# A decoder layer on one core: the first turnings of the feed-forward input stand in the last steps of the cross attention, and the first expert's weights are split beside the last shared chunk

**Trace summary.** One profiled execution on the slowest core, in us unless ns is written; L12 is line 12 of the kernel. 1 busy time (PEld: TensorE's weight loads), 2 busy tenths in 40 slices (PEclk: granted clock), 3 DMA queues, 4 the chain that ended last, 5 costly groups with the idle time before them and its releaser, 6 DMA issues.

```text
span 921.7 us, 16936 instructions
## 1 busy us (share of the span) xinstructions
PE 842.6 (91%) x5970; PEld 535.3 (58%) x5971; DVE 532.7 (58%) x852; ACT 479.6 (52%) x1223; POOL 308.5 (33%) x734
## 2 busy tenths in 40 slices
PE   3999999999999988699999999988789969999995
PEld 2544444444444336455574655654678858888884
DVE  5648778877887302545556555562345746666661
ACT  1322466776677762266536446441226246676762
POOL 7350223422342220975535445450003400000077
PEclk9999999999999977799999999998899989999998
DMA  8632410221120007500000000000000565687134
GB/s 233 217 104 91 163 46 28 70 71 45 30 70 4 3 1 250 173 1 2 1 1 1 1 1 1 2 1 1 1 1 35 199 230 183 228 278 264 50 104 154
DMA packets 50025, 76.87 MB, mean 83 GB/s; under 512 B 6752, under 2 KB 36512, under 8 KB 49952
## 3 DMA queue, kind: packets, MB, share of 16 engines
q1 hardware_dynamic: 36384, 58.99, 19.6%
q10 hardware_dynamic: 12032, 12.72, 4.1%
q0 software_dynamic: 1536, 4.20, 1.4%
HBM read 52.95 MB, written 22.68 MB: 82 GB/s over the span
## 4 chain that ended last, share of the span: by engine, by line
PE 73%; ACT 9%; DVE 6%; POOL 5%; issue 3%; DMA 1%; SPq 1%; ACTq 0%; DVEq 0%; POOLq 0%
PE ps L961 64%; ACT probs L768 4%; PE ps L1228 3%; POOL xn_all L680 2%; PE ps L968 2%; ACT px L821 2%; POOL expert_rows_in L671 1%; POOL x_all L687 1%; PE ps L1057 1%; PE ps L1399 1%; DVE nmx L1582 1%; DVE nmax L1514 1%; DVE stats L1443 1%; ACT osb L773 1%; DMA x_all<-x_dram 1%
## 5 line engine op out<-in xcount | busy, mean ns | idle before, releaser
L1514 DVE TENSOR_REDUCE nmax<-ps 128x2 f32<-128x1024 f32 (+1 forms) x192 | 178.2, 955 | 53.6 <-PE ps L961 49.8
L768 ACT ACTIVATE probs<-ps 128x512 f32<-128x512 f32 (+3 forms) x384 | 167.9, 490 | 76.4 <-PE ps L961 73.8
L821 ACT ACTIVATE px<-ps,nmx 128x154 f32<-128x154 f32 x256 | 96.2, 388 | 94.5 <-DVE nmx L1582 94.5
L610 POOL TENSOR_SCALAR_AFFINE_SELECT probs<-probs 128x128 f32<-128x128 f32 x256 | 73.2, 294 | 201.3 <-ACT probs L768 197.6
L651 POOL TENSOR_SCALAR px<-px,rsx 128x128 f32<-128x128 f32 x256 | 91.4, 378 | 112.4 <-DVE rsx L1598 112.1
L961 PE MATMUL ps<-probs,vp 128*32 128x256 f32 (+3 forms) x1536 | 105.9, 349 | 4.3 <-ACT osb L773 3.0
L1773 DVE TENSOR_TENSOR wgu_l<-wgu,wgu_h 128x2048 fp32r<-128x2048 f32 x31 | 71.1, 2292 | 64.2 <-ACT wgu_h L885 64.2
L961 PE MATMUL ps<-qst,kst 50*128 50x512 f32 (+3 forms) x384 | 86.8, 448 | 8.1 <-ACT probs L768 5.8
L961 PEld LDWEIGHTS ps<-qst,kst 50*128 50x128 f32 x384 | 36.6, 186 | 72.0 <-ACT probs L768 65.3
L680 POOL DMA_INDIRECT xn_all<-expert_rows_out,pos x16 | 22.9, 1432 | 157.0 <-DMA expert_rows_out<-yo 152.4
L885 ACT CAST wgu_h<-wgu 128x2048 fp32r x31 | 59.1, 1906 | 30.5 <-issue 25.0
(11 more groups left out here) (208 smaller groups left out, 1505.3 us busy)
## 6 DMA issues: line engine op xcount, KB each, us to landing
wgu<-wgu_dram SPq DMA_DIRECT2D x16, 1024.0 KB, 5.6
wdn<-wdn_dram SPq DMA_DIRECT2D x16, 512.0 KB, 6.7
qk_parts<-qp SPq DMA_DIRECT2D x8, 512.0 KB, 4.9
qst<-qk_parts SPq DMA_DIRECT2D x32, 128.0 KB, 2.6
kst<-qk_parts SPq DMA_DIRECT2D x32, 128.0 KB, 2.7
qk_parts<-qp ACTq DMA_DIRECT2D x8, 512.0 KB, 4.3
expert_rows_in<-zeros SPq DMA_DIRECT2D x31, 128.0 KB, 3.6
expert_rows_out<-yo ACTq DMA_DIRECT2D x31, 128.0 KB, 1.9
```

Of the source, the lines that this page charges most:

```text
L610: pool.affine_select(out=t, in_=t, compare_op=ALU.is_ge, fill=0.0, base=0, pattern=[[1, P]], channel_multiplier=-1).then_inc(cut_ready, 1)
L768: act.activation(probs[:, v % P_SLOTS, 0:n], ps[:, 4 + v % S_SLOTS, 0:n], ACT.Exp, scale=SELF_SCALE).then_inc(p_ready, 1)
L821: ins = act.activation(px[:, s, i, 0:SK], ps[:, bank + i % 2, i // 2 * SK:i // 2 * SK + SK], ACT.Exp, bias=nmx[:, s, i:i + 1], accum_out=s ...
L1514: dve.tensor_reduce(dst, ps[:, slot:slot + 2, 0:n], AX.X, ALU.max, negate=True).then_inc(m_taken, 1)
```

**Starting point.**

| | before |
|---|---|
| runs | 924.09, 931.54 and 939.71 us, median 931.54 |
| profiled execution | 923.52 us, span 921.7 us |
| mean granted TensorE clock | 0.965 of full |
| PE (matmul) busy | 842.6 us (91%) |
| DVE (VectorE) busy | 532.7 us (58%) |
| ACT (ScalarE) busy | 479.6 us (52%) |
| POOL (GpSimd) busy | 308.5 us (33%) |
| chain that ended last | PE 73%, ACT 9%, DVE 6%, POOL 5%, issue 3% |

**Task.**

```python
def layer(x, ctx):                       # x (2, 1024, 256), ctx (2, 154, 192), all float32
    x = x + causal_self_attention(layernorm(x), 16 heads of 16)
    x = x + cross_attention(layernorm(x), ctx, 16 heads of 64)      # 154 keys, ends in @ w_o + b_o
    return x + ffn(layernorm(x))

def _L0_ffn_ref(hidden_states, w_router, gate_up_proj, down_proj, w_gate, w_up, w_down):
    x = hidden_states.reshape(-1, h)                                 # 2048 tokens x 256
    logits = x @ w_router.T                                          # 16 experts, top 1
    _, top_idx = jax.lax.top_k(logits, TOP_K)
    mask = jax.nn.one_hot(top_idx, E, dtype=logits.dtype).sum(axis=1)
    scores = jax.nn.sigmoid(logits) * mask
    masked_inputs = scores.T[:, :, None] * x[None, :, :]
    gate_up = jnp.einsum('eth,ehf->etf', masked_inputs, gate_up_proj)  # 256 -> 2 x 512
    gate, up = jnp.split(gate_up, 2, axis=-1)
    expert_out = jnp.einsum('etf,efh->eth', up * jax.nn.silu(gate), down_proj)
    shared = jax.nn.silu(x @ w_gate.T) * (x @ w_up.T) @ w_down.T     # every token
    return shared + expert_out.sum(axis=0)
```

**Patch.**

- TensorE turns chunks 0 and 1 of the feed-forward input in the first two steps after the last scores of the cross attention, ahead of the transposes of the last probabilities, into PSUM banks 0 and 1, and 4 and 5 (`TURN_BANK`). ScalarE and VectorE take their high and low parts in the same steps. Before, both turnings came after the last output block.
- VectorE gives the starting credits of the shared expert (`hs_ready`, `us_taken`, `ds_taken`, `gs_silu`) ahead of the statistics and the scaling of the last chunk, not behind them.
- SyncE says that the first expert's weights are there (`w_here`) as soon as they and the scattered rows have come, ahead of the loads of the other four, not behind those loads and the tables.
- TensorE turns the rows of the first routed tile inside shared chunk 3, and waits for the last shared sum (`ds_taken`) behind the first tile's gate and up matmuls. VectorE takes the low part of that tile's rows ahead of the last shared sum.
- The high and low parts of the turned input lie in one buffer, chunk by chunk (`xnT_hl`), at a place in memory that the last steps of the cross attention leave free; two placeholder buffers were resized for that (one of them is left out below).

```diff
@@ -130,6 +130,9 @@
 BESIDES += [(g, "o", 3, n) for n, g in enumerate((68, 69, 70, 71))]
 BESIDES_BANK = (3, 2)
 XSTEPS = BESIDES[-1][0] + 1
+
+
+TURN_BANK = (0, 4, 4, 6)
 
 
 E, F = 16, 512
@@ -214,6 +217,8 @@
                 rsx = sb("rsx", [P, X_SLOTS, 4], F32, late)
                 wqx_s = sb("wqx_s", [P, FC, XI], F32, late)
                 wox_s = sb("wox_s", [P, PAIRS, C], F32, late)
+
+                apart = sb("apart", [P, 544], F32, late)
                 with ExitStack() as before_cross:
                     yT = [sb(f"yT{s}", [P, FC, CT], F32, before_cross) for s in range(2)]
                 qT = [sb(f"qT{s}", [P, PAIRS, CT], F32, late) for s in range(2)]
@@ -263,8 +268,7 @@
             wgu_s = sb("wgu", [P, WS, FC, 2 * F], F32, moe)
             wdn_s = sb("wdn", [P, WS, FF, C], F32, moe)
             with ExitStack() as shared:
-                xnT_h = sb("xnT_h", [P, FC, B * S], F32R, shared)
-                xnT_l = sb("xnT_l", [P, FC, B * S], F32R, shared)
+                xnT_hl = sb("xnT_hl", [P, NCH, 2, FC, CT], F32R, shared)
                 sgl = sb("sgl", [P, 2, CT], F32, shared)
                 prod = sb("prod", [P, 2, CT], F32, shared)
                 shT_h = sb("shT_h", [P, FF, CT], F32R, shared)
@@ -504,10 +508,12 @@
             sp.wait_ge(scattered, 16 * NBLK)
             for t in range(RS):
                 load_rows(sp, t, t)
+            sp.wait_ge(w_in[0], 32)
+            sp.sem_inc(w_here, 1)
             for s in range(1, WS):
                 load_expert(s, s)
             sp.wait_ge(tables_ready, 1)
-            for s in range(WS - 2):
+            for s in range(1, WS - 2):
                 sp.wait_ge(w_in[s], 32)
                 sp.sem_inc(w_here, 1)
             with sp.Fori(1, E // WS) as i:
@@ -808,6 +814,10 @@
                 act.wait_ge(qx_ready, c * PAIRS + (m + 1))
                 act.activation(qT[c % 2][:, m, :], ps[:, bank, :], ACT.Copy, scale=XSCALE).then_inc(qx_taken, 1)
 
+            def copy_turned(c):
+                act.wait_ge(t3_ready, c + 1)
+                act.copy(xnT_hl[:, c, 0], ps[:, TURN_BANK[c]:TURN_BANK[c] + 2, :]).then_inc(xnT3_ready, 1)
+
             for m in range(2):
                 take_queries(0, m, 4 + m)
             for g in range(XN + PV_LAG):
@@ -828,11 +838,9 @@
                 for f, (at, what, c, m) in enumerate(BESIDES):
                     if at == g and what == "q":
                         take_queries(c, m, BESIDES_BANK[f % 2])
-
-
-            def copy_turned(c):
-                act.wait_ge(t3_ready, c + 1)
-                act.copy(xnT_h[:, :, c * CT:(c + 1) * CT], ps[:, 4 + c % 2 * 2:6 + c % 2 * 2, :]).then_inc(xnT3_ready, 1)
+                if 0 <= g - XN < 2:
+                    act.wait_ge(wox_done, (NCH - 1) * CB)
+                    copy_turned(g - XN)
 
 
             def silu_shared(c):
@@ -845,8 +853,6 @@
                         act.wait_ge(prod_ready, c * FF + m)
                         act.copy(shT_h[:, m - 1, :], prod[:, (m - 1) % 2, :]).then_inc(shh_ready, 1)
 
-            for c in range(2):
-                copy_turned(c)
             silu_shared(0)
             for c in range(2, NCH):
                 copy_turned(c)
@@ -1277,11 +1283,21 @@
                     ins = mm(ps[:, bank, 0:C], qT[c % 2][:, p, m * P:(m + 1) * P], wox_s[:, p, :], p == 0, p == PAIRS - 1)
                 ins.then_inc(wox_done, 1)
 
+            def turn_for_moe(c):
+                pe.wait_ge(xn3_ready, c + 1)
+                if c < 2:
+                    pe.wait_ge(ex_ready, XN - 1 + c)
+                else:
+                    pe.wait_ge(xnT3l_ready, 2)
+                turn_rows(lambda k, f: xn_all[:, c * CB + k, f * P:(f + 1) * P], TURN_BANK[c], t3_ready)
+
             for m in range(2):
                 queries(0, m, 4 + m)
             for g in range(XSTEPS):
                 if g < XN:
                     scores_x(g)
+                elif g - XN < 2:
+                    turn_for_moe(g - XN)
                 if 0 <= g - T_LAG < XN:
                     turn_probs(g - T_LAG)
                 w = g - PV_LAG
@@ -1292,16 +1308,9 @@
                         besides(f, min(max(w + 1, 0), XN) // CB)
 
 
-            def turn_for_moe(c):
-                pe.wait_ge(xn3_ready, c + 1)
-                if c >= 2:
-                    pe.wait_ge(xnT3l_ready, c - 1)
-                turn_rows(lambda k, f: xn_all[:, c * CB + k, f * P:(f + 1) * P], 4 + c % 2 * 2, t3_ready)
-
             def shared_expert(c, meanwhile=None):
 
-                xh = xnT_h[:, :, bass.ds(c * CT, CT)]
-                xl = xnT_l[:, :, bass.ds(c * CT, CT)]
+                xh, xl = xnT_hl[:, c, 0], xnT_hl[:, c, 1]
 
                 def by_parts(out_, parts, start, stop):
 
@@ -1332,8 +1341,6 @@
                                        m == 0 and k % 2 == 0, m == FF - 1)
                 ins.then_inc(ds_ready, 1)
 
-            for c in range(2):
-                turn_for_moe(c)
             pe.wait_ge(ws_split, 1)
             pe.wait_ge(xnT3l_ready, 2)
             pe.wait_ge(wox_taken, NCH * CB)
@@ -1344,10 +1351,9 @@
 
             for c in range(NCH):
                 pe.wait_ge(xnT3l_ready, c + 1)
-                rows = slice(c * CT, (c + 1) * CT)
                 for f in range(FC):
-                    mm(ps[0:2 * E, c, :], wr_hl[:, f, :], xnT_h[:, f, rows], f == 0, f == FC - 1)
-                    ins = mm(ps[0:E, c, :], wr_hl[:, f, 0:E], xnT_l[:, f, rows], False, f == FC - 1)
+                    mm(ps[0:2 * E, c, :], wr_hl[:, f, :], xnT_hl[:, c, 0, f, :], f == 0, f == FC - 1)
+                    ins = mm(ps[0:E, c, :], wr_hl[:, f, 0:E], xnT_hl[:, c, 1, f, :], False, f == FC - 1)
                 ins.then_inc(lgT_ready, 1)
             pe.wait_ge(lgT_taken, 2)
             for k in range(NBLK):
@@ -1364,12 +1370,6 @@
                 for k in range(NBLK):
                     ins = mm(ps[:, 1, 0:E], onesb[:], onehotb[:, k, :], k == 0, k == NBLK - 1)
                 ins.then_inc(rank_ready, 1)
-
-
-            shared_expert(1, ranks)
-            shared_expert(2)
-            shared_expert(3)
-
 
 
             def turn_tile(i, s, d):
@@ -1408,12 +1408,15 @@
                     ins = mm(ps[:, 6 + s % 2, 0:C], hT[s % 2][:, m, :], w, m == 0, m == FF - 1)
                 ins.then_inc(de_ready, 1)
 
+            shared_expert(1, ranks)
+            shared_expert(2)
+            shared_expert(3, lambda: turn_tile(0, 0, 0))
+
             pe.sem_inc(de_ready, 1)
-            pe.wait_ge(ds_taken, NCH + 1)
             pe.wait_ge(tables_ready, 1)
-            turn_tile(0, 0, 0)
             gate_up(0, 0, 0)
             turn_tile(0, 0, 1)
+            pe.wait_ge(ds_taken, NCH + 1)
 
             def tile(i, s, left=NT):
                 turn_hidden(i, s)
@@ -1609,6 +1612,12 @@
             def scale_x(c):
                 norm_scale(lambda k: x_all[:, c * CB + k, :], lambda k: xn_all[:, c * CB + k, :], rstd2_ready, xn3_ready, c + NCH)
 
+            def turned_low(c):
+
+                dve.wait_ge(xnT3_ready, c + 1)
+                dve.tensor_tensor(xnT_hl[:, c, 1], ps[:, TURN_BANK[c]:TURN_BANK[c] + 2, :],
+                                  xnT_hl[:, c, 0].bitcast(F32), ALU.subtract).then_inc(xnT3l_ready, 1)
+
             dve.wait_ge(box_added, NCH)
             for g in range(XSTEPS):
                 if g < XN:
@@ -1621,6 +1630,9 @@
                 if 0 <= w < XN and w % CB == CB - 1:
                     dve.wait_ge(ox_ready, w // CB + 1)
                     dve.tensor_copy(qT[w // XS % 2][:, 2 * (w // CB % QUADS) + 1, :], ps[:, 3, :]).then_inc(ox_dve, 1)
+                    if w == XN - 1:
+                        turned_low(0)
+                        turned_low(1)
                 for f, (at, what, c, n) in enumerate(BESIDES):
                     if at == g and what == "o":
                         add_output(c, n, BESIDES_BANK[f % 2])
@@ -1628,14 +1640,14 @@
                         stats_x(c)
                     if (at, what, n) == (g - 2, "o", CB - 1):
                         scale_x(c)
-            stats_x(NCH - 1)
-            scale_x(NCH - 1)
-
-
             dve.sem_inc(hs_ready, 2)
             dve.sem_inc(us_taken, 2)
             dve.sem_inc(ds_taken, 1)
             dve.sem_inc(gs_silu, 2)
+            stats_x(NCH - 1)
+            scale_x(NCH - 1)
+
+
 
             def gate_shared(c, meanwhile=None):
 
@@ -1659,14 +1671,6 @@
                 do(dve.tensor_tensor(xc, xc, ps[:, 4:6, :].rearrange("p a (k c) -> p (a k) c", k=2), ALU.add))
                 dve.sem_inc(ds_taken, 1)
 
-            def turned_low(c):
-
-                dve.wait_ge(xnT3_ready, c + 1)
-                dve.tensor_tensor(xnT_l[:, :, c * CT:(c + 1) * CT], ps[:, 4 + c % 2 * 2:6 + c % 2 * 2, :],
-                                  xnT_h[:, :, c * CT:(c + 1) * CT].bitcast(F32), ALU.subtract).then_inc(xnT3l_ready, 1)
-
-            turned_low(0)
-            turned_low(1)
             gate_shared(0)
             turned_low(2)
             turned_low(3)
```

(9 more changed lines are left out.)

**Outcome.** The kernel now needs 2.5% less time.

The kernel after took 904.82 us, median of four runs (904.23 to 939.58), beside 929.5 us of before (924.09 to 939.71, four runs): a ratio of 0.975, 95% interval 0.9703 to 0.9797. In six more runs the same kernel took 909.89 us (902.68 to 913.86) beside 926.97 us of before: 0.983, interval 0.977 to 0.9895. The predicted 915 us were about 10 us too many for the first four runs and 5 for the six more, inside the range.

A forecast was written before the change was run, and what follows sets the result against it. The prediction took two idle stretches of TensorE on the path that sets the end, before the shared expert and before the first expert. Their gains, 8 + 8 = 16 us, gave 931.5 - 16 = 915 us, range 903 to 928 us.

The forecast's parts named there:

- The gap ahead of the shared expert: TensorE's idle stretch between cross attention and the shared expert; the first shared matmul follows the last addition, 7.3 us less.
- The price of the early turnings: Two turnings ahead of the last probabilities' transposes: one hides in a wait, the other costs about 1.0 us.
- The clock in the shared expert: In shared chunk 0, the clock should not fall without the idle stretch: 1.5 us back.
- The first expert: Idle stretch before the first expert: word given before the other experts' loads, 7 us less.
- the start of ScalarE's split of the weights: Split of the first expert's weights starts when ScalarE finishes the shared expert at 735.6 and ends at 737.5.
- a better clock behind the first expert: Behind the first expert's shortened idle stretch, a better clock gives about 1 us more.
- 16 us for the changed part: Sum of both shortened stretches: 8 us at the cross attention's end, 8 us before the first expert.
- 931.5 - 16: Whole kernel: the time before, 931.5 us, less the 16 us gain, gives 915 us.
- The way to a slower kernel: Turnings in in-order queues hold up the last value step, and chunk 3's turning waits for late rows: near 937 us.
- Whether it passes 2%: Whole kernel: chances of faster by over 2% 0.36, within 2% 0.60, slower by over 2% 0.04.

**Why the prediction was right in its mechanism, and 10 us too high.**

**The main cause.** Two idle stretches of TensorE became shorter. From the last output row to the first shared matmul it was 7.72 us and is 0.68: 7.04 us less, of which the early turnings give back 1.08. From the last product of the shared expert to the first expert matmul it was 13.44 us and is 7.54: 5.90 less. Together with what the clock gave and took behind them, the changed part of the kernel, from the last output row of chunk 2 to the end, went from 309.4 to 296.0 us in the first two profiles, 13.4 us less, and to 294.5 us when the same kernel was profiled again. Alone, the cross attention's half (early turnings and credits) made it 5.2 us shorter (timed ratio 0.9944, interval 0.9907 to 0.9981) and the first expert's half (early word, new order of the first tile) 7.6 us (0.9898, 0.9854 to 0.9942): 12.8 us in sum. With the new buffers alone both idle stretches were as before, 7.72 and 13.70 us.

**The gap ahead of the shared expert.** The prediction put 7.3 us on it, because nothing of chunks 0 and 1 depends on the last statistics; it measured 7.04. One detail was read wrongly: the prediction has the credits behind the low part of the turning, but in the kernel before they stand ahead of it, and it was the low part that TensorE waited 6.01 us for. The credits count all the same: with them alone put back behind the statistics, the first shared matmul waited 4.48 us for them, and the gap was 4.43 us.

**The price of the early turnings.** Predicted 1.0 us, measured 1.08: two turnings of 1.09 and 1.04 us, one in the shadow of the copies between the last transposes.

**The clock in the shared expert.** The prediction counted 1.5 us back, since without the idle stretch the clock should not fall. In shared chunk 0 it measured 1.90 (0.89 to 1.00 granted). What was not foreseen: the clock fell at the head of chunk 1 instead, from 1.00 before to 0.84. A matmul of 512 columns, 0.39 us long elsewhere, took 0.63 there, and 1.59 us went back, so the term was worth 0.3 us. The router's stretch just ahead of it, in which TensorE was busy 6.75 of 9.20 us, is no sufficient reason: before, TensorE was busy 6.79 of 9.20 us there and no fall followed. The fall goes with the closed gap, though not with it alone. It came in all four profiles in which the gap is 0.68 us and chunk 0 ran at 1.00; of the four with a gap of 4.43 to 7.72 us it came in one, with the first expert's half alone, where chunk 0 ran at 0.85. Why stays open.

**The first expert.** Predicted 7 us, measured 5.90. The mis-sized step is the start of ScalarE's split of the weights: the prediction lets it begin right behind ScalarE's last shared copy, but with no wait left ScalarE still stood 1.12 us there without a releaser, and what filled them is not shown. That the word of SyncE was the wait is borne out: with the word alone put back, ScalarE waited 4.42 us for it, and the stretch was 10.82 us, so beside the new order of the first tile's turning and row split the word is worth 3.3 us, and the order the other 2.6. The 1 us that the prediction adds for a better clock behind the first expert measured 1.22 in the first two profiles, but is not clear of scatter: from the first expert matmul to the end it was 172.1 to 175.0 us in the three profiles that treat the first expert as before, and 171.4 to 172.9 in the four that treat it as after.

**The sum and the time.** The prediction's 16 us for the changed part (8 for each half) were 2.6 too many, of which 1.1 lie in the first expert and 1.2 in the clock. The time was still 10 us under the forecast, and the step that failed is "931.5 - 16": it took the median of three runs as the level of the kernel before, and left the clock of unchanged stages out. In 36 later runs the kernel before had medians of 927.29 (24 runs) and 926.97 us (12), over 4 us less. And three of the first four runs of the kernel after, 904.2 to 905.0 us, had mean clocks of 0.976 to 0.981; the profiled one came 5.5 us earlier to the change than the profiled run of before, which had 0.965. That this is the clock and not the change is shown by the same program run again: its two profiles reach the change at 606.80 and 615.81 us, with a clock of 0.93 and 0.78 between the two attentions, and its six further runs had a median of 909.89 us. It is not the new places in memory either: with the old buffers and only the first expert's part changed, the change was reached at 606.80 us too, and with the new buffers alone at 639.03. Runs of equal mean clock differ by about what the changed part does: at 0.975 to 0.976, 918.1 to 920.4 us before and 905.0 after; at 0.964 to 0.966, 923.3 to 924.5 before and 912.0 to 913.9 after. The mean takes in the changed part, whose own clock rose from 0.95 to 0.97, so these differences of 9 to 15 us are if anything a little small.

The Trainium skill, page "TensorE: Matmul & The Clock Gate", Part 1, says that the default state is the throttled one and activity releases it, and that how many matmuls run at the lower clock differs between runs of one kernel. The trace agrees: in shared chunk 0 before, a matmul of 512 columns took 0.63 us behind the 6.01 us wait and 0.39 later on, and two runs of one program came to the change 9.0 us apart.

**The way to a slower kernel** that was named, a turning in the in-order queues that holds up the last value step, cost the 1.08 us above and no more; the first tile's rows came in time for the turning inside chunk 3.

**Whether it passes 2%** depends on the runs: the ratio was 0.975 (0.9703 to 0.9797) in the first comparison and 0.9833 (0.977 to 0.9895) in the second, on both sides of the bound. The prediction gave 0.36 to passing it and 0.60 to staying within it. That the first comparison passed it is owed to the good clocks of its three runs, which is luck.

**What to carry to other kernels.**

Credits that let the next stage start belong behind the last thing that this stage really needs, and ahead of work that happens to stand in the same queue: here that was worth 3.75 us. Word on a transfer belongs where it lands, not behind the issue of the next transfers: 3.3 us. Time that a closed gap gives back through the clock should not be counted before the next stage has been looked at: here 1.90 us came back and 1.59 went again. A change of 1 to 2% is sized stretch by stretch from a landmark ahead of it, and by timed runs at equal mean granted clock: the first two spans here differ by 18.9 us, the changed part by 13.4.

**What the runs showed of the hardware that was not expected.**

- One program on one core spread over 11.2 us in six runs (902.68 to 913.86), and its mean granted clock over 0.964 to 0.982; between two profiles of it 9.0 us lay ahead of the changed part, with the stretch from 300 to 400 us at a clock of 0.93 in one and 0.78 in the other.
- Where the idle stretch was closed, the lower clock moved instead of going away: 1.90 us came back in shared chunk 0, and 1.59 us were lost in chunk 1, whose first 40 matmuls had run at 1.00 before and ran at 0.84 after. All four profiles with the gap closed show this fall, and one of the four with a gap of 4.43 to 7.72 us.
